# Attention with a split from PSUM and other places, and expert weights split during the scatter

**Profiler page.** One profiled execution on the slowest core, in us unless ns is written; L12 is line 12 of the kernel. 1 busy time (PEld: TensorE's weight loads), 2 busy tenths in 40 slices (PEclk: granted clock), 3 DMA queues, 4 the chain that ended last, 5 costly groups with the idle time before them and its releaser, 6 DMA issues. The chain is left out here.

```text
span 1644.6 us, 34542 instructions
## 1 busy us (share of the span) xinstructions
PE 1420.3 (86%) x9809; PEld 917.8 (56%) x9810; DVE 994.5 (60%) x2264; ACT 765.6 (47%) x1577; POOL 694.3 (42%) x826
## 2 busy tenths in 40 slices
PE   3789998998998988998989967998853999999987
PEld 2445455545555545554555535554433888887776
DVE  5697766666776766766767646866555443444433
ACT  2365555554554554555545536110004555555544
POOL 3233433332441342343334222277774555555555
PEclk9699999999999999999999999999986999999999
DMA  8111111111111111111111111145561666665555
GB/s 261 62 58 60 55 56 57 56 59 60 49 56 56 60 57 45 60 59 58 59 57 57 45 39 59 52 141 193 182 217 43 101 95 99 96 102 96 94 92 77
DMA packets 134884, 134.88 MB, mean 82 GB/s; under 512 B 24128, under 2 KB 128320, under 8 KB 134720
## 3 DMA queue, kind: packets, MB, share of 16 engines
q1 hardware_dynamic: 108608, 96.96, 18.7%
q0 software_dynamic: 26112, 35.81, 12.8%
HBM read 34.49 MB, written 47.33 MB: 50 GB/s over the span
## 5 line engine op out<-in xcount | busy, mean ns | idle before, releaser
L654 DVE TENSOR_REDUCE mx<-score 128x1 f32<-128x384 f32 (+3 forms) x704 | 430.8, 638 | 223.2 <-PE score L536 210.2
L427 ACT ACTIVATE PR<-logit 128x512 f32<-128x512 f32 x640 | 368.1, 599 | 415.7 <-PE logit L558 413.3
L360 POOL TENSOR_SCALAR_AFFINE_SELECT PR<-PR 128x640 f32<-128x640 f32 (+2 forms) x384 | 178.6, 495 | 345.1 <-ACT PR L427 345.1
L535 PE MATMUL score<-KS,QS 96*128 96x128 bf16 (+3 forms) x1024 | 276.4, 314 | 46.5 <-issue 17.3
L1560 POOL DMA_INDIRECT out<-e_y,e_rows x136 | 210.6, 1549 | 173.2 <-issue 91.8
L558 PE MATMUL logit<-QS,KS 98*128 98x256 bf16 (+3 forms) x1024 | 243.1, 301 | 37.7 <-DMA QS<-nm 21.6
L535 PEld LDWEIGHTS score<-KS,QS 96*128 96x128 bf16 x1024 | 102.7, 100 | 213.2 <-DVE mx L654 103.5
L1449 PE MATMUL e_pu<-e_w,e_xT 128*128 x816 | 212.5, 396 | 0.0
L536 PE MATMUL score<-tri,identb 128*128 128x128 bf16 x1024 | 204.5, 227 | 0.0
L345 POOL TENSOR_TENSOR rem<-qf,part 128x512 f32<-128x512 f32 x64 | 74.3, 1160 | 294.4 <-ACT part L411 294.4
L571 PE MATMUL opsum<-PR,V_sb 128*32 128x512 f32 (+3 forms) x2048 | 190.7, 445 | 7.0 <-POOL PR L360 5.2
(11 more groups left out here) (156 smaller groups left out, 1957.0 us busy)
## 6 DMA issues: line engine op xcount, KB each, us to landing
QS<-part SPq DMA_DIRECT2D x384, 64.0 KB, 2.6
KS<-part SPq DMA_DIRECT2D x384, 64.0 KB, 2.6
e_rows<-sorted_rows SPq DMA_DIRECT2D x136, 129.0 KB, 2.6
out<-sums SPq DMA_DIRECT2D x16, 512.0 KB, 3.2
x_sb<-x SPq DMA_DIRECT2D x3, 2048.0 KB, 18.5
x_sb<-ew SPq DMA_DIRECT2D x12, 512.0 KB, 6.8
out<-e_y,e_rows POOLq DMA_INDIRECT x136, 3.9
x_sb<-x SPq DMA_DIRECT2D x4, 512.0 KB, 5.2
```

The source lines that it names most:

```text
L360: pool.affine_select(out=v, in_=v, compare_op=ALU.is_ge, fill=0.0, base=0, pattern=([[0, v.shape[1]]] if k < 2 else []) + [[1, P]], channe ...
L427: act.activation(PR[:, g % 2, (u - LAG) // 5, (u - LAG) % 5, :], logit[:, n % 2, :], ACT.Exp).then_inc(logit_free, 1)
L535: pe.matmul(out, QS[0:ROWS1, h, qt * P:(qt + 1) * P], KS[0:ROWS1, h, 0:cols], start=True, stop=False)
L654: dve.tensor_reduce(mx[:, g % 2, heads[0]:heads[0] + len(heads), qt], score[:, n % 3, 0:cols * len(heads)].rearrange("p (j k) -> p j k", k ...
```

**Starting point.**

| | before |
|---|---|
| time, median of 3 | 1653.43 us (1653.0 to 1654.34) |
| profiled execution, its own time | 1646.51 us |
| its span | 1644.6 us |
| granted TensorE clock, mean | 0.956 |
| TensorE (PE) busy | 1420.3 us, 86% |
| weight loads (PEld) busy | 917.8 us, 56% |
| VectorE (DVE) busy | 994.5 us, 60% |
| ScalarE (ACT) busy | 765.6 us, 47% |
| GpSimd (POOL) busy | 694.3 us, 42% |

**Task.**

```python
x = L0_attn_x                      # (16, 512, 256) float32
# attention
Q, K, V = (einsum('bsd,hkd->bhsk', layernorm(x), W) for W in (WQ, WK, WV))
scores = where(causal, einsum('bhqd,bhkd->bhqk', Q, K) / sqrt(16), -inf)
attn = einsum('bhqk,bhkv->bhqv', softmax(scores), V)
x = x + einsum('bhsv,hdv->bsd', attn, WO)
# experts
xf = layernorm(x).reshape(-1, 256)
scores = sigmoid(xf @ gate_w.T)
sel = top_k(scores + expert_bias, 2)
routed = xf[tok_idx] * scores_sorted            # sorted by expert
out_r = (silu(routed @ w1[e].T) * (routed @ w3[e].T)) @ w2[e].T
shared = (silu(xf @ sw1.T) * (xf @ sw3.T)) @ sw2.T
x = x + shared.at[tok_idx].add(out_r * scores_sorted)
```

**Patch.** Four things change. (1) Q and K come out of PSUM in four operations instead of five: ScalarE writes the high part straight from PSUM, VectorE takes it from PSUM for the remainder, ScalarE casts the middle part, GpSimd subtracts the low one; the buffer qf goes, and the normalised rows get a buffer of their own. A misc bank is now free after VectorE's remainder, where it was free after ScalarE's first copy. (2) The tasks stand at other places; the ten logit units stand at places 4 to 16, so that the last two fall into the next step; the turn of the maxima is at place 12 where it was at 13, and P·V runs as two runs of two key blocks at places 6 and 8. (3) The loop over pairs of batches is written out for all 16 batches, as are the blocks of the scatter on SyncE, ScalarE and VectorE. (4) The expert weights are split into their parts by ScalarE and VectorE block by block during the scatter, the low part in place in x and the high part in the buffer big.

```diff
-    yield Batch(0)
-    yield Batch(1)
-    with eng.Fori(0, (NB - 4) // 2) as i:
-        yield Batch(2, i)
-        yield Batch(3, i)
-    yield Batch(NB - 2)
-    yield Batch(NB - 1)
+    for c in range(NB):
+        yield Batch(c)
...
-    (("OT", (2,)), ("Q0", (3, 4)), ("K0", (5, 7))),
-    (("OT", (3,)), ("Q1", (3, 4)), ("K1", (6, 7)), ("AT0", (9,)), ("AT1", (10,))),
-    (("OT", (1,)), ("V0", (1, 7)), ("V1", (8, 11))),
-    (("OT", (1,)), ("WO0", (1, 2)), ("WO1", (4, 7)), ("X0", (8,)), ("X1", (10,))),
+    (("OT", (1,)), ("Q0", (2, 3)), ("K0", (7, 9))),
+    (("OT", (1,)), ("Q1", (2, 3)), ("K1", (7, 8)), ("AT0", (10,)), ("AT1", (12,))),
+    (("OT", (1,)), ("V0", (2, 3)), ("V1", (7, 8)), ("WO0", (9, 11))),
+    (("OT", (1,)), ("WO1", (2, 3)), ("X0", (7,)), ("X1", (9,))),
...
-LAG = 4
-TURN = 13
-MID_LAG = 3
-PLACES = LAG + U2
-PV_AT = (4, 6, 8, 10)
-EVAC_O_AT = 11
-NORM_AT = ((2, 2), (2, 4), (2, 6), (2, 8))
+TURN = 12
+LOW_LAG = 1
+MID_LAG = 2
+PLACES = 14
+LOGIT_AT = (4, 5, 6, 8, 9, 10, 12, 13, 15, 16)
+PV_AT = {6: (0, 1), 8: (2, 3)}
+EVAC_O_AT = 10
+NORM_AT = ((0, 8), (1, 4), (1, 12), (2, 4))
 EARLY = 4
 MORE = (NB - EARLY) * TB // NG
...
-    qf = sb("qf", [P, 2, S])
-
-    xn = qf[:].rearrange("p a (b d) -> p (a b) d", d=D)
+    xn = sb("xn", [P, TB, D])
...
-        def split_rem(b, t):
-
-            half, qk, n = proj(t)
-            pool.wait_ge(high_ready, b.times(4, n + 1))
-            if not (b.first and n < 2):
-
-                pool.wait_ge(parts_ready, b.times(4, n - 1))
-            pool.tensor_tensor(rem[:, n % 2, :], qf[:, n % 2, :], part[:, half, qk, 0, :], ALU.subtract).then_inc(rem_ready, 1)
...
                 split = [t for t in tasks(b, g) if t[0] in "QK"]
-                for t in split:
-                    split_rem(b.next, t)
+                if not (b.first and g == 0):
+                    mask_pair(*group_before(b, g), 1)
                 for t in split[:1]:
                     split_low(b.next, t)
                 mask_pair(b, g, 0)
                 for t in split[1:]:
                     split_low(b.next, t)
-                mask_pair(b, g, 1)
+        mask_pair(Batch(NB - 1), NG - 1, 1)
...
-                if not (b.first and k < 2):
-                    act.wait_ge(parts_ready, b.times(4, k - 1))
                 if not b.first:
 
                     for g in (2 * half, 2 * half + 1):
                         act.wait_ge(stacked[g], b.times(16 * 2 * NPROD))
-                act.activation(qf[:, k % 2, :], src, ACT.Copy, scale=QSCALE if qk == 0 else 1.0).then_inc(qf_ready, 1)
-                act.wait_ge(qf_ready, b.times(4, k + 1))
-                act.activation(part[:, half, qk, 0, :], qf[:, k % 2, :], ACT.Copy).then_inc(high_ready, 1)
+                act.activation(part[:, half, qk, 0, :], src, ACT.Copy, scale=QSCALE if qk == 0 else 1.0).then_inc(high_ready, 1)
...
+        def split_mid(b, t):
+
+            half, qk, k = proj(t)
+            act.wait_ge(rem_ready, b.times(4, k + 1))
+            act.activation(part[:, half, qk, 1, :], rem[:, k % 2, :], ACT.Copy).then_inc(mid_ready, 1)
+
+        def exp_unit(b, g, k):
+
+            n = g * U2 + k
+            act.wait_ge(logit_full, b.times(NG * U2, n + 1))
+            if k == 0 and not (b.first and g < 2):
+
+                act.wait_ge(o_full, b.times(NG, g - 1))
+            act.activation(PR[:, g % 2, k // 5, k % 5, :], logit[:, n % 2, :], ACT.Exp).then_inc(logit_free, 1)
+
         def step(b, g):
             for u in range(PLACES):
-                if u >= LAG:
-                    n = g * U2 + u - LAG
-                    act.wait_ge(logit_full, b.times(NG * U2, n + 1))
-                    if u == LAG and not (b.first and g < 2):
-
-                        act.wait_ge(o_full, b.times(NG, g - 1))
-                    act.activation(PR[:, g % 2, (u - LAG) // 5, (u - LAG) % 5, :], logit[:, n % 2, :], ACT.Exp).then_inc(logit_free, 1)
+                if u + PLACES in LOGIT_AT and not (b.first and g == 0):
+                    exp_unit(*group_before(b, g), LOGIT_AT.index(u + PLACES))
+                if u in LOGIT_AT:
+                    exp_unit(b, g, LOGIT_AT.index(u))
                 for t in due(b, g, u):
                     evac(whose(b, g, t)[0], t, misc_no(b, g, t), misc_bank(b, g, t))
+                for t in due(b, g, u - MID_LAG):
+                    if t[0] in "QK":
+                        split_mid(whose(b, g, t)[0], t)
...
-                return qf_ready, who.times(4, proj(kind)[2] + 1)
+                return rem_ready, who.times(4, proj(kind)[2] + 1)
...
-                    if u >= LAG:
-                        logit_unit(b, g, u - LAG)
+                    if before and u + PLACES in LOGIT_AT:
+                        logit_unit(*before, LOGIT_AT.index(u + PLACES))
+                    if u in LOGIT_AT:
+                        logit_unit(b, g, LOGIT_AT.index(u))
                     for t, k in parts_at(b, g, u):
                         whole = t[:2] in ("OT", "AT", "X0", "X1")
                         do(t, *whose(b, g, t), misc_bank(b, g, t), two_before(b, g, t), None if whole else k)
                     if before and u in PV_AT:
-                        pv(*before, PV_AT.index(u))
+                        for kb in PV_AT[u]:
+                            pv(*before, kb)
...
-        def split_mid(b, t):
+        def split_rem(b, t, bank):
+
             half, qk, n = proj(t)
-            dve.wait_ge(rem_ready, b.times(4, n + 1))
-            dve.tensor_copy(part[:, half, qk, 1, :], rem[:, n % 2, :]).then_inc(mid_ready, 1)
+            dve.wait_ge(high_ready, b.times(4, n + 1))
+            if not (b.first and n < 2):
+
+                dve.wait_ge(parts_ready, b.times(4, n - 1))
+            dve.scalar_tensor_tensor(out=rem[:, n % 2, :], in0=misc[:, bank, :], scalar=QSCALE if qk == 0 else 1.0,
+                                     in1=part[:, half, qk, 0, :], op0=ALU.mult, op1=ALU.subtract).then_inc(rem_ready, 1)
...
-                    for t in due(b, g, u - MID_LAG):
-                        if t[0] in "QK":
-                            split_mid(whose(b, g, t)[0], t)
+                    for t in due(b, g, u - LOW_LAG):
+                        low_parts(t, whose(b, g, t)[0], misc_bank(b, g, t))
...
+    w_high, w_low = sem("ew_high"), sem("ew_low")
+    T.ew = [nc.alloc_sbuf_tensor_at(n, [P, PIECES, KB * S], F32R, offset=at)
+            for n, at in (("ew_hi", T.big_at), ("ew_lo", T.x_at))]
+
+    def raw(k):
+
+        return x[:, BLK * k:BLK * k + BLK, :].rearrange("p a d -> p (a d)")
...
-            sp.dma_start(dyn(x, k * BLK, BLK), ew_dram[bass.ds(k * P, P), :].rearrange("p (a n) -> p a n", a=BLK)).then_inc(T.w_in, 16)
+            sp.wait_ge(rows_ready, BLK * (k + 1))
+            sp.wait_ge(sum_ready, 2 * (k + 1))
+            sp.dma_start(x[:, k * BLK:(k + 1) * BLK, :],
+                         ew_dram[k * P:(k + 1) * P, :].rearrange("p (a n) -> p a n", a=BLK)).then_inc(T.w_in[k], 16)
...
+        def high(k):
+
+            act.wait_ge(T.w_in[k], 16)
+            act.wait_ge(up_full, 4 * (k + 1))
+            act.activation(T.ew[0][:, k, :], raw(k), ACT.Copy).then_inc(w_high, 1)
...
+                if j:
+                    high((j - 1) * (ROUND + 1) + u)
+            if j:
+                high(j * (ROUND + 1) - 1)
...
+        def low(k):
+
+            dve.wait_ge(w_high, k + 1)
+            dve.tensor_tensor(T.ew[1][:, k, :], raw(k), T.ew[0][:, k, :], ALU.subtract).then_inc(w_low, 1)
+
+        for j in range(ROUNDS):
             for u in range(ROUND + 1):
+                if (k := (j - 1) * (ROUND + 1) + u - 1) >= 0:
+                    low(k)
                 token_rows(j * (ROUND + 1) + u, u % 2, j * 2 + u // 2)
...
-                if not t.c:
-                    for who in range(2):
-                        pe.wait_ge(w_ready[who], made(PIECES, who))
...
-        act.wait_ge(T.w_in, 16 * PIECES)
-        for came, high, _ in pieces:
-            act.activation(high, came, ACT.Copy).then_inc(whigh_ready, 1)
...
-        low_parts(dve, 0)
...
-        low_parts(pool, 1)
```

More of the change, by code:

```diff
@@ L155, in two_before, with group_before @@
     return x, *whose(sb, k, x)
+def group_before(b, g):
+    return (b, g - 1) if g else (b.prev, NG - 1)
 def parts_at(b, g, u):
@@ L246, in attention @@
     misc_full = sem("misc_full")
-    qf_ready, rem_ready, mid_ready, parts_ready = sem("qf_ready"), sem("rem_ready"), sem("mid_ready"), sem("parts_ready")
+    rem_ready, mid_ready, parts_ready = sem("rem_ready"), sem("mid_ready"), sem("parts_ready")
     high_ready = sem("high_ready")
@@ L364, in _ @@
             if t[0] in "QK":
-                split_rem(Batch(0), t)
                 split_low(Batch(0), t)
@@ L441, in _ @@
             evac(Batch(k), t, n, n % 2)
+            if n and PRO[n - 1][0][0] in "QK":
+                split_mid(Batch(0), PRO[n - 1][0])
         for b in batches(act):
@@ L446, in _ @@
                     root(1)
+        for place in LOGIT_AT:
```

(65 more changed lines are left out.)

**Outcome.** The changed kernel takes 1568.57 us (median of 4 runs, 1566.39 to 1571.22); the kernel before took 1653.88 us beside it.

What follows compares the result with a forecast made beforehand. TensorE was taken to pace attention, losing time in short stops, with the weight split on the expert stage's path. 17 + 11 + 16 = 44 us and a few more gave 1653 - 47 = 1606 us, between 1584 and 1630.

Steps and rivals of the forecast that it cites:

- the loop: Attention, loop over pairs of batches: five TensorE stops of about 3.5 us before a score go when written out, about 17 us.
- the copy of the maxima: Attention, before the logits: turning the maxima one place earlier halves TensorE's 21.6 us wait for their copy, about 11 us.
- the expert weights: Expert stage start: with weights split during the scatter, the first product needs only the first token tile's split; some 16 us go.
- the places: Attention: the evener spread of the logits over the places saves a few us beyond the 44 us sum.
- the split of Q and K: Attention: 64 subtractions of about 1.16 us leave GpSimd, one PSUM operation replaces VectorE's 0.90 us cast; counted as zero.
- GpSimd waits anyway: Attention, split: GpSimd waits for ScalarE anyway, so taking subtractions off it alone gives nothing.
- VectorE loses little: Attention, split: replacing VectorE's 0.90 us cast by one operation on PSUM costs it little either way; counted as zero.
- the later release of the PSUM bank: Attention, split: the bank is freed later but has free places behind it; counted as zero.
- the scatter would not be disturbed: Scatter: paced by GpSimd's issues, one each 1.26 us, which VectorE's twelve extra subtractions were expected not to disturb.
- The way to the slower side: Attention, P·V at place 6: waiting 0.8 us for masks in 64 steps returns 51 us, about 1660 us; slower: chance 0.05.

**Why the direction was right and the size was wrong.**

The kernel became 85 us faster, 1653.88 to 1568.57 us; forecast were 47 us: 17 for the loop, 11 for the copy of the maxima, 16 for the expert weights and a few for the places, with nothing for the split of Q and K. The direction was right, and the loop and the weights were right in kind, but the largest part of the gain was not in the sum.

**The main cause.** Attention is paced by TensorE, which was busy in 833 of the 925 us from 60 us to its end, and attention's part of the profile went from 985.3 to 912.7 us. Three sources make nearly all of the 85 us: the loop written out (30.0 us when done alone to the kernel before), the split of Q and K in four operations (17.1 us alone), and the new places together with P·V in two runs (32.0 us: the kernel with places and P·V as before, all else as changed, took 1600.57 us). With 8.4 us for the weights the sum is 87.5 us. These kernels were timed on different occasions, so each figure can be off by some microseconds.

**The places and P·V, forecast at "a few" us: the step that failed most.** The forecast took the spread of the logits over the 14 places of a step for a small extra and had no term for P·V, the product of the softmax weights with V. On the new places two runs of P·V instead of four save 14.3 us (1582.90 to 1568.57 us); on the old places going from four runs to two costs 40.2 us (1600.57 to 1640.75 us, 0.9694 and 0.9946 of the kernel before). A run of P·V does cost TensorE something of its own: two more runs in each of 64 steps raise P·V's busy time from 165.9 to 192.2 us, 0.2 us for each of the 128 runs. But on the old places P·V's last run stood just ahead of the last three logits of a step, and logits waited only 10.4 us for ScalarE's Exp. With P·V merged at places 6 and 8 they waited 52.1 us, and TensorE's mean clock from 60 us to the end of attention fell from 0.98 to 0.96. That the last run hid the Exp is read from these waits; merging also moved P·V's first run and put the copy of O one place earlier on ScalarE, which no run separates. The spread of the logits is what takes the wait away on the new places: with the ten logits in a row again, nothing else changed, the kernel took 1600.19 us and logits waited 38.5 us, against 2.6 us. So two runs and the spread belong together; four runs with the logits in a row on the new places were not tried. The Trainium skill, TensorEngine Tiling (Array Packing), section Tiling Modes, states that changing the tiling mode drains the engine. P·V's matmuls use 32 columns and their neighbours 128; that a run costs 0.2 us agrees, but no run here tells a drain from another cost of beginning a run.

**The loop, forecast at 17 us: mis-sized.** The mechanism was right: five stops of about 3.5 us, which went when the loop was written out. The forecast read the stops alone. The stretch behind one shows the second half of the price, in the kernel before (length, busy us of PE, PEld, DVE, ACT and POOL with counts, then PEclk third from the end):

```profile
634.00:638.00 4.00, 0.50 (x3) 0.22 (x3) 1.48 (x4) 2.09 (x5) 1.35 (x3) 0.98 0.03 8
638.00:642.00 4.00, 3.83 (x25) 3.31 (x25) 2.34 (x4) 0.00 (x0) 0.00 (x0) 0.59 0.17 55
```

TensorE works 0.50 of 4 us, and in the next 4 us the granted clock is 0.59 on average, so mostly at 1.2 and not 2.4 GHz. That is (1 - 0.59) x 4 = 1.6 us more for each turn, an estimate. Five turns make 26 us so. In the profile, attention of the kernel before is 26.9 us shorter with the loop written out: TensorE is idle 21.2 us less and busy 5.7 us less. The whole kernel gained 30.0 us by it, and lost 29.6 us with the loop put back into the changed one; the last 3 us or so are not shown singly.

**The split, forecast at zero: wrong.** The forecast reasoned that GpSimd waits anyway, that VectorE loses little, and that the later release of the PSUM bank has free places behind it. But VectorE's reductions decide when scores, the turn of the maxima and its copy can go on, and VectorE stood behind GpSimd. In 600 us of the kernel before it waited 13.8 us for GpSimd's remainder, and its cast came in two lengths: 21 of 43 took 0.42 us with nothing running on GpSimd, and 22 took 1.36 us, each beside a subtraction of GpSimd that began some 0.08 us earlier. One of each in VectorE's timeline, 662 to 669 us:

```profile
663.16 0.42 DVE L678 CAST part<-rem 128x512 bf16<-128x512 f32 x1
...
665.79 1.36 DVE L678 CAST part<-rem 128x512 bf16<-128x512 f32 x1 [0.45 <-POOL rem L345]
```

and in GpSimd's:

```profile
665.71 1.15 POOL L351 TENSOR_TENSOR part<-rem,part 128x512 bf16<-128x512 f32 x1
```

The subtraction from PSUM that replaces the cast takes 678 to 693 ns every time, and VectorE no longer waits there for a remainder of GpSimd's. With the split alone PE was as busy as before and idle 17.2 us less. Among the stops that went are 3.8 us in front of logits for the copy of the maxima, 8.7 in front of scores for VectorE, and 4.7 in front of P·V for GpSimd's masks. The later release of the bank was not free, but cheap: 3.2 us of stops that the kernel before does not have. The kernel with the split alone also has the normalisation at its new places and GpSimd's masks in their new order, which no run separates from the split.

**The maxima's copy, forecast to save 11 us: the size came, the mechanism is not shown.** The forecast was that the maxima, turned at place 12 instead of 13, would halve the wait of the logits for their copy. These stops went from 21.6 to 14.4 us, and without the one in front of the program's first logit (5.8 and 8.9 us) from 15.8 to 5.5 us. But the step left out that the turn itself needs VectorE's last reductions: TensorE now waits 27.1 us in front of the turn, 6.9 before, so the two waits together grew from 28.5 to 41.5 us. No run moved the turn alone. In the six kernels with the turn at place 12 the wait in front of it is 15 to 30 us, in the five with it at 13 it is 5 to 8 us. And the saving in front of the logits does not simply follow the turn: without the program's first logit their wait was 12.6 us with only the loop put back and the turn still at 12, and 3.7 us with all places back, the turn at 13 and P·V in two runs.

**The weights, forecast at 16 us: half.** The first expert product follows the first transposes after 2.0 instead of 17.3 us, as forecast. The step that failed is that the scatter would not be disturbed by VectorE's twelve subtractions. GpSimd's issues took 131.0 instead of 124.2 us, and each of the ten that last 1.22 us or more overlaps one of the subtractions in time, as the longest does in these two timelines of the changed kernel, 1150 to 1154 us; VectorE:

```profile
1151.54 1.21 DVE L1357 TENSOR_TENSOR ew_lo<-x_sb,ew_hi 128x1024 fp32r<-128x1024 f32 x1
```

and GpSimd:

```profile
1150.36 0.96 POOL L1058 DMA_INDIRECT sorted_rows<-rows,idx  x1 [0.30 <-issue]
1151.62 1.96 POOL L1058 DMA_INDIRECT sorted_rows<-rows,idx  x1 [0.30 <-issue]
```

For all twelve subtractions the issue that is under way when one ends, ends itself 0.83 to 0.84 us later, and together these twelve issues are 7.0 us longer than 0.96 us each. With the weights split late again the issues were back at 125.2 us and the kernel took 1576.94 us, 8.4 us more. The Trainium skill, SBUF — State Buffer, section SBUF: two separate sides, states that VectorE with two SBUF inputs and a GpSimd operation that reads SBUF lock a shared port pair against each other, for the whole of an instruction. The issue's row indices lie in SBUF. The trace agrees for one direction: an issue of 0.96 us lasts 1.96 us beside a subtraction of 1.21 us with both inputs in SBUF. The other is not seen, as the subtractions that begin within an issue take the same 1.21 to 1.22 us.

**The way to the slower side** was that P·V would wait for masks, now made in the next step, 0.8 us in each of 64 steps. It did not come: TensorE has no wait for the masks left, and had 5.2 us of them before.

**What to carry to other kernels.**

In this kernel the engine that sets the pace lost time in two ways, in stops and in what a stop does to its clock; a loop's turn of 3.5 us cost 5 to 6 us, so count both. Merging small runs of work on the pacing engine can cost more than it saves: two runs of P·V for four lost 40 us on the old places and won 14 us on the new ones. Ask what the runs stood in front of, spread the work that waits first, then merge. Before a step gets an earlier place, ask whether what it needs is ready by then: here TensorE waits 27.1 us in front of the earlier turn of the maxima. Before work is moved beside GpSimd's DMA issues, ask whether its operands both lie in SBUF.

**What the runs showed that I had not expected.**

The parts of the change do not add up one by one. Undone singly from the changed kernel, the loop (29.6 us), the four runs of P·V (14.3 us), all places (72.2 us) and the weights (8.4 us) make 124 us of an 85 us gain, without the split. The surplus is in places and P·V: undone singly they cost 72.2 and 14.3 us, undone together only 32.0 us.
